# A sigmoid autoencoder on one core: the last chunks' logits in two sets of four banks, and the end of w ahead of the bias

## Chip, cores, metric

One NeuronCore of a Trainium2 chip. The metric is the device time of one execution in microseconds (us), the median of several runs.

## What is computed

```
x [1024, 10202] float32, w [10202, 32], b [32]
h = sigmoid(x @ w + b)        # [1024, 32]
y = sigmoid(h @ w.T)          # [1024, 10202]
```

x is read once and y is written once, 41.8 MB each; w is 1.3 MB.

## The kernel before, in words

The 1024 rows are 8 tiles of 128. A tile's 10202 columns are 80 blocks of 128, taken in 20 rounds of 4 blocks and in 5 chunks of 4 rounds (2048 columns; the last chunk has 2010). For a tile t and a chunk c:

- SyncE loads the chunk of x (`load`, L123), 1 MB, into one of ten slots (two tiles of five chunks). The loads of tile t+2 are issued when TensorE has turned the chunk of tile t in that slot (L128).
- TensorE turns (transposes) each round's four blocks into one of three PSUM banks `turn_ps` (`turn`, L312). VectorE copies the bank to SBUF (L241, for the last round L244 and L245).
- TensorE multiplies the turned blocks with w, 4 blocks side by side in four column groups of one bank `sum_ps` (`add`, L320). At the end of the tile VectorE copies the four partial sums (`copy_quarters`, L251), and one matmul adds them (`add_quarters`, L327) and leaves h before the sigmoid, repeated on four partition groups. ScalarE makes h of it, with the bias (`hidden`, L195).
- TensorE makes a chunk's logits (`decode`, L338): four matmuls of 32 rows by 512 columns into the four banks `logit_ps`. Each shows as two in the trace, so a chunk is x8. `decode` first waits until ScalarE has finished with the chunk before, as there is one set of banks.
- ScalarE makes the chunk's outputs (`probs`, L181): two sigmoids over two banks each. Between the two it issues the store of the chunk before (`store`, L170), 1 MB. A chunk of tiles 2 and up first waits until the store two tiles back has left its slot of y.

In the loop over the tiles the logits of two chunks of tile t-2 and three of tile t-1 stand between the turns and adds of tile t, so TensorE has other work while ScalarE empties `logit_ps`. After the last tile's adds nothing is left but logits: chunk 3 of tile 6, `add_quarters` of tile 7, chunk 4 of tile 6, and the five chunks of tile 7 (L381 to L387 of the kernel before). On ScalarE the matching order is `probs` of (6, 3), `hidden` of tile 7, `probs` of (6, 4), and those of tile 7 (L224 to L230).

PSUM has eight banks here: three `turn_ps`, one `sum_ps`, four `logit_ps`.

At the start w comes in as rows: SyncE issues four transfers of its first 8192 rows (`w_loads`, L132, 256 KB each, to 32 partitions each), and behind them ten chunks of x. ScalarE issues four tiny loads of the bias (L208), waits until GpSimd has zeroed the third part of `w_raw` (L151, `w_padded`), and then issues seven loads of the last 2010 rows of w (`w_end_loads`, L211): four with 15 rows of 4 KB, and three with a single row (4, 4 and 3.2 KB). VectorE transposes the three parts of w into `w_sb` (L260, the first waits for `w_loaded`, the third for `w_end_loaded`) and later into `w_cols` (L266). TensorE begins to turn when the first chunk of x has landed and GpSimd has built `ident` and `same_d` (`consts_ready`, the last instruction of L158).

Of the kernel before, what the change touches and what calls it, by code (L numbers as in the profile page):

```python
# [5 lines left out]
def rec_autoencoder(nc: bass.Bass, x: bass.AP, w: bass.AP, b: bass.AP, y: bass.AP):  # L6
# [11 lines left out]
    ROWS, V = x.shape  # L18
    D = w.shape[1]
    P = 128  # L20
    G = P // D
    TILES = ROWS // P
# [3 lines left out]
    ROUNDS = BLOCKS // ROUND  # L26
# [3 lines left out]
    CHUNKS = ROUNDS // CHUNK_ROUNDS  # L30
    BANK = 512
    TURN_BANKS = 3
    TURNED = 2 * CHUNK_ROUNDS
    PART = D * P
    PARTS = -(-V // PART)
    PART_BLOCKS = PART // P
    EVACS = 2
    LATE = 2
# [10 lines left out]
    with ctx:  # L49
        def sb(name, shape, dt=f32):  # L50
            return ctx.enter_context(nc.sbuf_tensor(name, shape, dt))

        def pb(name, shape):
            return ctx.enter_context(nc.psum_tensor(name, shape, f32))

        def sem(name):
            return ctx.enter_context(nc.semaphore(name))
# [7 lines left out]
        h_sb = sb("h_sb", [P, 2, P])  # L65
        bias = sb("bias", [P, 1])
# [6 lines left out]
        w_raw = y_sb[:, 2 * CHUNKS - 2:, :].rearrange("p a b -> p (a b)")[:, 0:PARTS * D * D].rearrange(  # L73
            "p (m j d) -> p m j d", j=D, d=D)

        turn_ps = [pb(f"turn_ps{i}", [P, BANK]) for i in range(TURN_BANKS)]
        sum_ps = pb("sum_ps", [P, BANK])
        logit_ps = pb("logit_ps", [P, G * BANK])

        w_padded = sem("w_padded")  # L80
# [4 lines left out]
        bias_loaded = sem("bias_loaded")  # L85
# [5 lines left out]
        round_copied = sem("round_copied")  # L91
# [3 lines left out]
        h_ready = sem("h_ready")  # L95
        logits_ready = sem("logits_ready")
        probs_ready = sem("probs_ready")
        stored = [sem(f"stored{i}") for i in range(2 * CHUNKS)]

        full = (PARTS - 1) * PART  # L100
        end_blocks = (V - full) // P
        end = full + end_blocks * P
        w_loads = [(w_raw[g * D:(g + 1) * D, 0:PARTS - 1, :, :].rearrange("p m j d -> p m (j d)"),
                    w[0:full, :].rearrange("(m i g j) d -> g i m (j d)", m=PARTS - 1, i=D, g=G)[g])
                   for g in range(G)]
        w_end_loads = [(w_raw[g * D:g * D + end_blocks, PARTS - 1, :, :].rearrange("p j d -> p (j d)"),
                        w[full:end, :].rearrange("(i g j) d -> g i (j d)", i=end_blocks, g=G)[g])
                       for g in range(G)]
        for g in range(G):
            n = min(D, V - end - g * D)  # L110
            if n > 0:
                at = g * D + end_blocks
                w_end_loads.append((w_raw[at:at + 1, PARTS - 1, 0:n, :].rearrange("p j d -> p (j d)"),
                                    w[end + g * D:end + g * D + n, :].rearrange("(o j) d -> o (j d)", o=1)))

        block = ctx.enter_context(nc.Block())

        @block.sync
        def _(sp):
            def load(t, parity, c):  # L120
                cols = chunk_cols(c)
                slot = parity * CHUNKS + c
                sp.dma_start(x_sb[:, slot, 0:cols.stop - cols.start],  # L123
                             x_tiles[t, :, cols]).then_inc(x_loaded[slot], 16)

            def tile_step(t, parity):
                for c in range(CHUNKS):
                    sp.wait_ge(round_turned, ROUNDS * t + (c + 1) * CHUNK_ROUNDS)  # L128
                    load(t + 2, parity, c)

            for to, rows in w_loads:
                sp.dma_start(to, rows).then_inc(w_loaded, 16)  # L132
            for t in range(2):
                for c in range(CHUNKS):
                    load(t, t, c)
            with sp.Fori(0, (TILES - 2) // 2) as i:
                for e in range(2):
                    tile_step(2 * i + e, e)
            for slot in range(2 * CHUNKS):
                sp.wait_ge(stored[slot], 16 * TILES // 2)  # L140
# [23 lines left out]
        @block.scalar  # L164
        def _(act):
            def store(t, parity, c):
                cols = chunk_cols(c)
                slot = parity * CHUNKS + c
                act.wait_ge(probs_ready, EVACS * (CHUNKS * t + c + 1))
                act.dma_start(y_tiles[t, :, cols],  # L170
                              y_sb[:, slot, 0:cols.stop - cols.start]).then_inc(stored[slot], 16)

            def probs(t, parity, c, uses):
                slot = parity * CHUNKS + c
                if uses is not None:
                    act.wait_ge(stored[slot], 16 * uses)
                act.wait_ge(logits_ready, CHUNKS * t + c + 1)  # L177
                cols = y_sb[:, slot, :].rearrange("p (k g j) -> p g k j", g=G, j=D)
                for e in range(EVACS):
                    per = G // EVACS  # L180
                    nc.scalar.activation(  # L181
                        cols[:, e * per:(e + 1) * per, :, :],
                        logit_ps[:, e * per * BANK:(e + 1) * per * BANK].rearrange(
                            "p (g k j) -> p g k j", g=per, j=D),
                        ACT.Sigmoid).then_inc(probs_ready, 1)
                    if e == 0 and (uses is not None or c or parity):

                        if c:
                            store(t, parity, c - 1)
                        else:  # L190
                            store(t - 1, 1 - parity, CHUNKS - 1)

            def hidden(t, parity):
                act.wait_ge(sum_ready, t + 1)
                nc.scalar.activation(h_sb[:, parity, :], sum_ps[:, P:2 * P], ACT.Sigmoid,  # L195
                                     bias=bias[:, 0:1]).then_inc(h_ready, 1)

            def tile_step(t, parity, late_uses, uses):
                for c in range(CHUNKS):
                    if c == 1:  # L200
                        hidden(t - 1, 1 - parity)
                    if c < LATE:
                        probs(t - 2, parity, CHUNKS - LATE + c, late_uses)
                    else:
                        probs(t - 1, 1 - parity, c - LATE, uses)

            for g in range(G):
                act.dma_start(bias[g * D:(g + 1) * D, 0:1], b.rearrange("(d o) -> d o", o=1)).then_inc(bias_loaded, 16)  # L208
            act.wait_ge(w_padded, 1)
            for to, rows in w_end_loads:  # L210
                act.dma_start(to, rows).then_inc(w_end_loaded, 16)  # L211
            act.wait_ge(consts_ready, 1)
            nc.scalar.activation(warm[0:1, 0:1], ident[0:1, 0:1], ACT.Sigmoid)  # L213
            act.wait_ge(bias_loaded, 16 * G)
            hidden(0, 0)
            for c in range(CHUNKS - LATE):
                probs(0, 0, c, None)
            tile_step(2, 0, None, None)
            tile_step(3, 1, None, 1)
            with act.Fori(0, (TILES - 4) // 2) as i:  # L220
                tile_step(2 * i + 4, 0, i + 1, i + 1)
                tile_step(2 * i + 5, 1, i + 1, i + 2)
            last = (TILES - 1) % 2
            probs(TILES - 2, 1 - last, CHUNKS - LATE, TILES // 2 - 1)  # L224
            hidden(TILES - 1, last)
            for c in range(CHUNKS - LATE + 1, CHUNKS):
                probs(TILES - 2, 1 - last, c, TILES // 2 - 1)
            for c in range(CHUNKS):
                probs(TILES - 1, last, c, TILES // 2 - 1)
            store(TILES - 1, last, CHUNKS - 1)  # L230

        @block.vector
# [64 lines left out]
        def _(pe):  # L297
# [29 lines left out]
                nc.tensor.matmul(sum_ps[:, P:2 * P], same_d[:, :], quarters[:, :],  # L327
                                 start=True, stop=True).then_inc(sum_ready, 1)

            def decode(t, parity, c, first):  # L330
                if c == 0:
                    pe.wait_ge(h_ready, t + 1)
                if not first:
                    pe.wait_ge(probs_ready, EVACS * (CHUNKS * t + c))
                for g in range(G):
                    at = slice(g * D, (g + 1) * D)
                    cols = w_cols[at, c * CHUNK_BLOCKS:(c + 1) * CHUNK_BLOCKS, :].rearrange("d k j -> d (k j)")
                    ins = nc.tensor.matmul(logit_ps[:, g * BANK:(g + 1) * BANK], h_sb[at, parity, :], cols,  # L338
                                           start=True, stop=True)
                ins.then_inc(logits_ready, 1)  # L340

# [32 lines left out]
            with pe.Fori(0, (TILES - 2) // 2) as i:  # L374
                for e in range(2):
                    t = 2 * i + 2 + e
# [3 lines left out]
                            decode(t - 1, 1 - e, c - LATE, False)  # L380
            last = (TILES - 1) % 2  # L381
            add(TILES - 1, last, CHUNKS - 1)
            decode(TILES - 2, 1 - last, CHUNKS - LATE, False)
            add_quarters(TILES - 1)
            decode(TILES - 2, 1 - last, CHUNKS - LATE + 1, False)
            for c in range(CHUNKS):
                decode(TILES - 1, last, c, False)  # L387


# [21 lines left out]
```

## Time and profile before

| | |
|---|---|
| median of 3 runs | 215.75 us (215.69 to 215.90) |
| the profiled execution, its time | 215.16 us |
| its span, first to last instruction | 213.3 us |
| busy: TensorE matmul, VectorE, ScalarE | 175.3, 113.2, 81.9 us |
| DMA traffic | 85.06 MB, mean 399 GB/s |
| TensorE's granted clock, mean | 0.931 |

The profiled execution lies 0.59 us below the median of the runs and is 1.86 us longer than its own span. A busy share is an average over three stages: a start without TensorE, a long middle, and a tail with only logits, sigmoids and stores.

### The profile page before, as it was taken

To read this page: it belongs to the slowest core of one execution; us is meant where nothing else is said; L and a number is where in the kernel's file an instruction comes from. 1 tells how busy PE (TensorE), PEld (TensorE's weight loads), DVE (VectorE), ACT (ScalarE), POOL (GpSimd) and SP (SyncE) were. 2 spreads that over 40 slices of the span, in tenths; PEclk is the share of its full clock that TensorE was granted. 3 is DMA by queue.
4 is the path that set the end of the run, shared out by engine and by line. 5 is a ranking of instruction groups with operands and counts; after the bars stand their busy time and mean duration, and the time that the engine had idled before them with its cause. 6 is when DMAs were issued, how large, how long until landed. Compare 5 with 4: busy or idle time off the path is not lost.

```text
span 213.3 us, 5610 instructions
## 1 busy us (share of the span) xinstructions
PE 175.3 (82%) x2256; PEld 118.3 (55%) x2256; DVE 113.2 (53%) x182; ACT 81.9 (38%) x90; POOL 3.0 (1%) x12
## 2 busy tenths in 40 slices
PE   0059877899999999999999999999999998356430
PEld 0057666657676776676676677767766764010000
DVE  0339899966764675467556746664665562000000
ACT  0200000035543553454355435444545453743450
POOL 5000000000000000000000000000000000000000
PEclk9999999999999999999999999999999999755555
DMA  6999999999999999999999999999999999999567
GB/s 149 274 365 424 421 419 420 424 414 422 426 425 424 420 424 427 419 425 419 432 422 430 422 425 429 422 433 419 433 422 430 420 415 416 418 416 383 227 287 308
DMA packets 12170, 85.06 MB, mean 399 GB/s; under 512 B 1599, under 2 KB 1599, under 8 KB 3966
## 3 DMA queue, kind: packets, MB, share of 16 engines
q1 hardware_dynamic: 6080, 42.84, 49.7%
q10 hardware_dynamic: 6078, 42.05, 47.5%
q8 instruction: 9, 0.15, 0.3%
q14 instruction: 3, 0.02, 0.0%
HBM read 43.09 MB, written 41.79 MB: 398 GB/s over the span
## 4 chain that ended last, share of the span: by engine, by line
PE 75%; issue 6%; ACT 5%; DMA 5%; DVE 5%; SPq 1%; ACTq 0%; DVEq 0%
PE turn_ps L312 34%; PE logit_ps L338 23%; PE sum_ps L320 17%; ACT y_sb L181 5%; DMA x_sb<-in_r_x_dram 5%; DVE turned L241 4%; SPq L132 1%; DVE w_sb L260 1%; PE sum_ps L327 1%; DVE w_cols L266 0%; ACTq L170 0%; DVE turned L245 0%; DVEq L239 0%; ACTq L177 0%; ACTq L220 0%
## 5 line engine op out<-in xcount | busy, mean ns | idle before, releaser
L241 DVE COPY turned<-turn_ps 128x512 f32<-128x512 f32 x152 | 94.6, 683 | 54.9 <-PE turn_ps L312 54.8
L181 ACT ACTIVATE y_sb<-logit_ps 128x1024 f32<-128x1024 f32 x80 | 77.6, 1022 | 87.4 <-PE logit_ps L338 87.4
L312 PE MATMUL turn_ps<-ident,x_sb 128*128 128x128 f32 (+1 forms) x640 | 86.8, 283 | 16.8 <-DMA x_sb<-in_r_x_dram 13.0
L312 PEld LDWEIGHTS turn_ps<-ident,x_sb 128*128 128x128 f32 (+1 forms) x640 | 70.0, 143 | 46.4 <-issue 35.1
L338 PE MATMUL logit_ps<-w_cols,h_sb 32*128 32x512 f32 x320 | 50.9, 708 | 13.4 <-ACT y_sb L181 13.4
L320 PE MATMUL sum_ps<-turned,w_sb 128*32 128x128 f32 (+1 forms) x1280 | 43.3, 276 | 0.5 <-ACT h_sb L195 0.5
L320 PEld LDWEIGHTS sum_ps<-turned,w_sb 128*32 128x32 f32 (+1 forms) x1280 | 32.5, 109 | 11.5 <-ACT h_sb L195 5.3
L338 PEld LDWEIGHTS logit_ps<-w_cols,h_sb 32*128 32x128 f32 x320 | 13.5, 198 | 27.5 <-ACT y_sb L181 18.0
L195 ACT ACTIVATE h_sb<-sum_ps,bias 128x128 f32<-128x128 f32 x8 | 2.9, 368 | 32.8 <-PE sum_ps L327 32.8
L260 DVE STREAM_TRANSPOSE w_sb<-y_sb 128x1024 f32<-128x1024 f32 x3 | 6.1, 2048 | 9.0 <-DMA y_sb<-in_L_rec_w_dram 9.0
L266 DVE STREAM_TRANSPOSE w_cols<-y_sb 128x1024 f32<-128x1024 f32 x3 | 5.9, 1973 | 0.0
L244 DVE COPY turned<-turn_ps 128x384 f32<-128x384 f32 x8 | 4.4, 550 | 0.0
L213 ACT ACT_TABLE_LOAD x1 | 1.3, 1283 | 5.9 <-issue 5.9
L251 DVE COPY quarters<-sum_ps 128x128 f32<-128x128 f32 x8 | 2.3, 292 | 2.3 <-PE sum_ps L320 2.0
L327 PE MATMUL sum_ps<-quarters,same_d 128*128 128x128 f32 x16 | 3.2, 281 | 0.0
L327 PEld LDWEIGHTS sum_ps<-quarters,same_d 128*128 128x128 f32 x16 | 2.4, 191 | 0.8 <-issue 0.8
L245 DVE COPY turned<-turn_ps 90x128 f32<-90x128 f32 x8 | 2.2, 278 | 0.0
L158 POOL TENSOR_SCALAR_AFFINE_SELECT same_d<-same_d 128x128 f32<-128x128 f32 x4 | 1.2, 308 | 0.6
L151 POOL MEMSET y_sb<- 128x1024 f32 x1 | 1.0, 951 | 0.3 <-POOLq L400 0.3
L153 POOL TENSOR_SCALAR_AFFINE_SELECT ident<-ident 128x128 f32<-128x128 f32 x1 | 0.3, 292 | 0.2 <-POOL ident L152 0.2
L213 ACT ACTIVATE warm<-ident 1x1 f32<-1x1 f32 x1 | 0.2, 202 | 0.0
L155 POOL MEMSET same_d<- 128x128 f32 x1 | 0.2, 204 | 0.1
(5 smaller groups left out, 0.6 us busy)
## 6 DMA issues: line engine op xcount, KB each, us to landing
x_sb<-in_r_x_dram SPq DMA_DIRECT2D x32, 1024.0 KB, 21.8
out_dram<-y_sb ACTq DMA_DIRECT2D x32, 1024.0 KB, 17.4
x_sb<-in_r_x_dram SPq DMA_DIRECT2D x8, 1005.0 KB, 24.1
out_dram<-y_sb ACTq DMA_DIRECT2D x8, 1005.0 KB, 17.2
y_sb<-in_L_rec_w_dram SPq DMA_DIRECT2D x4, 256.0 KB, 5.0
y_sb<-in_L_rec_w_dram ACTq DMA_DIRECT2D x4, 60.0 KB
bias<-in_L_rec_b_dram ACTq DMA_DIRECT2D x4, 0.1 KB, 4.7
y_sb<-in_L_rec_w_dram ACTq DMA_DIRECT2D x2, 4.0 KB
```

The lines of the kernel that those rows point to most:

```text
L181: nc.scalar.activation(cols[:, e * per:(e + 1) * per, :, :], logit_ps[:, e * per * BANK:(e + 1) * per * BANK].rearrange("p (g k j) -> p g ...
L195: nc.scalar.activation(h_sb[:, parity, :], sum_ps[:, P:2 * P], ACT.Sigmoid, bias=bias[:, 0:1]).then_inc(h_ready, 1)
L241: nc.vector.tensor_copy(turned[:, slot, :], bank[:, :]).then_inc(round_copied, 1)
L244: nc.vector.tensor_copy(turned[:, slot, 0:whole], bank[:, 0:whole])
L245: nc.vector.tensor_copy(turned[0:LAST, slot, whole:], bank[0:LAST, whole:]).then_inc(round_copied, 1)
L251: nc.vector.tensor_copy(quarters[:, :], sum_ps[:, 0:P]).then_inc(quarters_copied, 1)
L260: nc.vector.transpose(w_sb[:, blocks, :].rearrange("p i d -> p d i"), w_raw[:, m, :, :].rearrange("p j d -> p d j")).then_inc(w_rows_ready, 1)
L266: nc.vector.transpose(w_cols[:, blocks, :].rearrange("p i j -> p j i"), w_raw[:, m, :, :]).then_inc(w_cols_ready, 1)
L312: ins = nc.tensor.transpose(bank[0:n, j * P:(j + 1) * P], x_sb[:, slot, at:at + n], ident[:, :])
L320: ins = nc.tensor.matmul(sum_ps[j * D:(j + 1) * D, 0:P], w_sb[0:n, ROUND * r + j, :], turned[0:n, (parity * ROUNDS + r) % TURNED, j * P:(j ...
L327: nc.tensor.matmul(sum_ps[:, P:2 * P], same_d[:, :], quarters[:, :], start=True, stop=True).then_inc(sum_ready, 1)
L338: ins = nc.tensor.matmul(logit_ps[:, g * BANK:(g + 1) * BANK], h_sb[at, parity, :], cols, start=True, stop=True)
```

## The change

- `turn_ps` and `sum_ps` become parts of one tensor `work_ps` of four banks. The last chunks' logits alternate between `logit_ps` and `work_ps`: (6, 3) in `logit_ps`, (6, 4) in `work_ps`, (7, 0) in `logit_ps`, (7, 1) in `work_ps`, and so on.
- `decode` of tile 7 waits for the `probs` of two chunks back in place of one (`behind=1`). `decode` of (6, 4) has no wait on `probs` and waits for VectorE's last copy out of `turn_ps` and for h of tile 7, which has read `sum_ps`.
- On ScalarE `hidden` of tile 7 goes ahead of `probs` of (6, 3).
- The end of w comes in five transfers in place of seven: two of 16 rows of 4 KB (the sixteenth row is one of the former single rows), two of 15 rows, one single row of 3.2 KB. ScalarE issues them ahead of the bias loads. SyncE's order is as it was, with w first.

```diff
+        work_ps = pb("work_ps", [P, (TURN_BANKS + 1) * BANK])
+        turn_ps = [work_ps[:, i * BANK:(i + 1) * BANK] for i in range(TURN_BANKS)]
+        sum_ps = work_ps[:, TURN_BANKS * BANK:]
...
+        two = 2 * D
+        pieces = w[full:V - (V - full) % two, :].rearrange("(a r) d -> a (r d)", r=two)
+        w_end_loads = [(w_raw[g * D:g * D + end_blocks + 1, PARTS - 1, :, :].rearrange("p j d -> p (j d)"),
+                        pieces[::2, g * D * D:(g + 1) * D * D]) for g in range(2)]
+        w_end_loads += [(w_raw[g * D:g * D + end_blocks, PARTS - 1, :, :].rearrange("p j d -> p (j d)"),
+                         w[full:end, :].rearrange("(i g j) d -> g i (j d)", i=end_blocks, g=G)[g])
+                        for g in range(2, G)]
+        n = V - end - two
+        at = two + end_blocks
+        w_end_loads.append((w_raw[at:at + 1, PARTS - 1, 0:n, :].rearrange("p j d -> p (j d)"),
+                            w[V - n:V, :].rearrange("(o j) d -> o (j d)", o=1)))
...
-            for g in range(G):
-                act.dma_start(bias[g * D:(g + 1) * D, 0:1], b.rearrange("(d o) -> d o", o=1)).then_inc(bias_loaded, 16)
             act.wait_ge(w_padded, 1)
             for to, rows in w_end_loads:
                 act.dma_start(to, rows).then_inc(w_end_loaded, 16)
+            for g in range(G):
+                act.dma_start(bias[g * D:(g + 1) * D, 0:1], b.rearrange("(d o) -> d o", o=1)).then_inc(bias_loaded, 16)
...
-            probs(TILES - 2, 1 - last, CHUNKS - LATE, TILES // 2 - 1)
             hidden(TILES - 1, last)
-            for c in range(CHUNKS - LATE + 1, CHUNKS):
-                probs(TILES - 2, 1 - last, c, TILES // 2 - 1)
+            probs(TILES - 2, 1 - last, CHUNKS - 2, TILES // 2 - 1)
+            probs(TILES - 2, 1 - last, CHUNKS - 1, TILES // 2 - 1, work_ps)
             for c in range(CHUNKS):
-                probs(TILES - 1, last, c, TILES // 2 - 1)
+                probs(TILES - 1, last, c, TILES // 2 - 1, work_ps if c % 2 else logit_ps)
...
-            def decode(t, parity, c, first):
+            def decode(t, parity, c, first, logits=logit_ps, behind=0):
                 if c == 0:
                     pe.wait_ge(h_ready, t + 1)
                 if not first:
-                    pe.wait_ge(probs_ready, EVACS * (CHUNKS * t + c))
+                    pe.wait_ge(probs_ready, EVACS * (CHUNKS * t + c - behind))
...
-            decode(TILES - 2, 1 - last, CHUNKS - LATE, False)
+            decode(TILES - 2, 1 - last, CHUNKS - 2, False)
             add_quarters(TILES - 1)
-            decode(TILES - 2, 1 - last, CHUNKS - LATE + 1, False)
+            pe.wait_ge(round_copied, ROUNDS * TILES)
+            pe.wait_ge(h_ready, TILES)
+            decode(TILES - 2, 1 - last, CHUNKS - 1, True, work_ps)
             for c in range(CHUNKS):
-                decode(TILES - 1, last, c, False)
+                decode(TILES - 1, last, c, False, work_ps if c % 2 else logit_ps, 1)
```

## Rows read from the trace of the kernel before

**Rows 1.** The page: DMA share and traffic in 40 slices of the span.
```profile
DMA  6999999999999999999999999999999999999567
GB/s 149 274 365 424 421 419 420 424 414 422 426 425 424 420 424 427 419 425 419 432 422 430 422 425 429 422 433 419 433 422 430 420 415 416 418 416 383 227 287 308
```

**Rows 2.** Windows from the middle to the end: from:to, length, engines, clock, DMA share, GB/s.
```profile
100.00:120.00 20.00, 20.00 (x277) 13.72 (x277) 11.85 (x21) 9.13 (x11) 0.00 (x0) 1.00 1.01 426
187.00:189.50 2.50, 2.09 (x8) 0.55 (x8) 0.00 (x0) 0.18 (x1) 0.00 (x0) 0.50 1.01 416
197.00:213.30 16.30, 4.78 (x20) 1.03 (x16) 0.00 (x0) 5.81 (x6) 0.00 (x0) 0.50 0.67 276
201.59:202.27 0.68, 0.22 (x4) 0.00 (x0) 0.00 (x0) 0.33 (x1) 0.00 (x0) 0.50 0.06 24
```

**Rows 3.** Timeline of the last chunk (7, 4): start, duration, engine, line.
```profile
203.93 2.09 PE L338 MATMUL logit_ps<-w_cols,h_sb 32*128 32x512 f32 x8 [2.12 <-ACT y_sb L181]
206.15 1.02 ACT L181 ACTIVATE y_sb<-logit_ps 128x1024 f32<-128x1024 f32 x1 [2.27 <-PE logit_ps L338]
...
208.12 0.34 ACTq L170 DMA_DIRECT2D out_dram<-y_sb  x1
```

**Rows 4.** Issue to landing, us: stores issued at 170.00, 189.34, 201.97, 206.17, 208.12.
```profile
out_dram<-y_sb ACTq DMA_DIRECT2D x1, 1005.0 KB, 17.5
out_dram<-y_sb ACTq DMA_DIRECT2D x1, 1005.0 KB, 10.9
out_dram<-y_sb ACTq DMA_DIRECT2D x1, 1024.0 KB, 5.9
out_dram<-y_sb ACTq DMA_DIRECT2D x1, 1024.0 KB, 4.2
out_dram<-y_sb ACTq DMA_DIRECT2D x1, 1005.0 KB, 4.8
```

**Rows 5.** Timeline where the tail begins: logits (6, 3), the sum, two activations.
```profile
180.01 1.14 PE L338 MATMUL logit_ps<-w_cols,h_sb 32*128 32x512 f32 x8 [1.04 <-ACT y_sb L181]
...
181.08 0.49 PE L327 MATMUL sum_ps<-quarters,same_d 128*128 128x128 f32 x2
181.28 1.02 ACT L181 ACTIVATE y_sb<-logit_ps 128x1024 f32<-128x1024 f32 x1 [1.32 <-PE logit_ps L338]
...
183.10 0.37 ACT L195 ACTIVATE h_sb<-sum_ps,bias 128x128 f32<-128x128 f32 x1
```

**Rows 6.** Timeline of the start.
```profile
0.74 0.95 POOL L151 MEMSET y_sb<- 128x1024 f32 x1 [0.29 <-POOLq L400]
0.75 1.81 SPq L132 DMA_DIRECT2D y_sb<-in_L_rec_w_dram  x4
0.75 1.85 ACTq L208 DMA_DIRECT2D bias<-in_L_rec_b_dram  x4
...
2.64 3.22 ACTq L211 DMA_DIRECT2D y_sb<-in_L_rec_w_dram  x7
...
5.89 1.28 ACT L213 ACT_TABLE_LOAD   x1 [5.89 <-issue]
...
8.95 2.00 DVE L260 STREAM_TRANSPOSE w_sb<-y_sb 128x1024 f32<-128x1024 f32 x1 [8.95 <-DMA y_sb<-in_L_rec_w_dram]
...
13.04 5.66 PE L312 MATMUL turn_ps<-ident,x_sb 128*128 128x128 f32 x32 [13.04 <-DMA x_sb<-in_r_x_dram]
14.17 0.69 DVE L241 COPY turned<-turn_ps 128x512 f32<-128x512 f32 x1 [3.21 <-PE turn_ps L312]
```

**Rows 7.** Windows of the start, columns as in rows 2.
```profile
5.33:8.90 3.57, 0.00 (x0) 0.00 (x0) 0.00 (x0) 1.49 (x2) 0.00 (x0) 1.00 0.97 263
8.90:13.00 4.10, 0.00 (x0) 0.00 (x0) 2.00 (x1) 0.00 (x0) 0.00 (x0) 1.00 1.03 301
13.00:20.00 7.00, 6.96 (x67) 6.30 (x68) 5.37 (x9) 0.00 (x0) 0.00 (x0) 1.00 1.01 416
```

**Rows 8.** The page: a DMA queue, and issues by line with KB each.
```profile
q8 instruction: 9, 0.15, 0.3%
...
y_sb<-in_L_rec_w_dram ACTq DMA_DIRECT2D x4, 60.0 KB
```

More of the change, by code:

```diff
@@ L74, in rec_autoencoder @@
             "p (m j d) -> p m j d", j=D, d=D)
-        turn_ps = [pb(f"turn_ps{i}", [P, BANK]) for i in range(TURN_BANKS)]
-        sum_ps = pb("sum_ps", [P, BANK])
+        work_ps = pb("work_ps", [P, (TURN_BANKS + 1) * BANK])
+        turn_ps = [work_ps[:, i * BANK:(i + 1) * BANK] for i in range(TURN_BANKS)]
+        sum_ps = work_ps[:, TURN_BANKS * BANK:]
         logit_ps = pb("logit_ps", [P, G * BANK])
@@ L105, in rec_autoencoder @@
                    for g in range(G)]
-        w_end_loads = [(w_raw[g * D:g * D + end_blocks, PARTS - 1, :, :].rearrange("p j d -> p (j d)"),
-                        w[full:end, :].rearrange("(i g j) d -> g i (j d)", i=end_blocks, g=G)[g])
-                       for g in range(G)]
-        for g in range(G):
[L110 to L114, printed above, removed]
+        two = 2 * D
[7 more added lines that the diff above has]
+        at = two + end_blocks
+        assert 0 < n <= D
+        w_end_loads.append((w_raw[at:at + 1, PARTS - 1, 0:n, :].rearrange("p j d -> p (j d)"),
+                            w[V - n:V, :].rearrange("(o j) d -> o (j d)", o=1)))
         block = ctx.enter_context(nc.Block())
@@ L171, in store, with probs @@
                               y_sb[:, slot, 0:cols.stop - cols.start]).then_inc(stored[slot], 16)
-            def probs(t, parity, c, uses):
+            def probs(t, parity, c, uses, logits=logit_ps):
                 slot = parity * CHUNKS + c
@@ L182, in probs @@
                         cols[:, e * per:(e + 1) * per, :, :],
-                        logit_ps[:, e * per * BANK:(e + 1) * per * BANK].rearrange(
+                        logits[:, e * per * BANK:(e + 1) * per * BANK].rearrange(
                             "p (g k j) -> p g k j", g=per, j=D),
@@ L205, in tile_step @@
                         probs(t - 1, 1 - parity, c - LATE, uses)
-            for g in range(G):
-                act.dma_start(bias[g * D:(g + 1) * D, 0:1], b.rearrange("(d o) -> d o", o=1)).then_inc(bias_loaded, 16)
             act.wait_ge(w_padded, 1)
@@ L337, in decode @@
                     cols = w_cols[at, c * CHUNK_BLOCKS:(c + 1) * CHUNK_BLOCKS, :].rearrange("d k j -> d (k j)")
-                    ins = nc.tensor.matmul(logit_ps[:, g * BANK:(g + 1) * BANK], h_sb[at, parity, :], cols,
+                    ins = nc.tensor.matmul(logits[:, g * BANK:(g + 1) * BANK], h_sb[at, parity, :], cols,
                                            start=True, stop=True)
```

## The prediction

> **What bounds the kernel now.** I read the traffic line of the page first, as the kernel moves 85 MB and computes little. From the fourth slice to the thirty-sixth the DMA share is 9 and the traffic 414 to 433 GB/s [rows 1]. In the middle TensorE is busy without a gap as well, at the full clock [rows 2]: each alone would hold the pace. They are not tied to each other there, because loads and stores are far ahead or behind: a store issued at 170.00 lands 17.5 us later [rows 4]. So the DMA engines enter the tail with a backlog.
>
> Then the tail. The chain of waits there is a ring without overlap: logits of a chunk 2.09 us, at granted clock 0.50, the lower of the two levels (1.2 GHz), then two sigmoids, then the next logits [rows 2, 3]. The next logits would start at 208.1, so a chunk takes 4.2 us. By that view the change has a large prize. The window from 197 to the end has a DMA share of 0.67 and 276 GB/s [rows 2], which seems to agree: the stores wait for ScalarE.
>
> The third view speaks against it. I add issue and time to landing of single stores [rows 4]: 189.34 + 10.9 = 200.24, 201.97 + 5.9 = 207.87, 206.17 + 4.2 = 210.37, 208.12 + 4.8 = 212.92. There are five stores from the first to the last of these, so (212.92 - 200.24) / 5 = 2.54 us for each, and 2.5 and 2.55 us for the last two steps, although they were issued 4.2 and 1.95 us apart. A landing follows the landing before it and not the issue. What is busy between the stores? In the dip from 201.59 to 202.27 the share is 0.06, one engine of sixteen, with 24 GB/s [rows 2]. A store's sixteenth is 64 KB; in 2.54 us that is 25.8 GB/s, the pace of one engine that never rests (426 / 16 = 26.6 in the middle). So fifteen engines catch up with ScalarE and idle, and **one engine lags**, has a backlog up to the last store, and sets the end: 212.9, and 0.4 us later the span ends. That the low average is a wait of all engines is the trap of the 276.
>
> A rule beside it: the Trainium skill, "DMA: Bandwidth & Descriptors", section "Latency and other measured facts", says that of the sixteen engines numbers 7 and 15 are usually slower in traces, with a guess at a cause in the GpSimd path. The trace agrees that one is slower, with no DMA from GpSimd.
>
> **The tail, part by part.** Removed: the wait of each `decode` for the `probs` just before it. New order: the sum ends at about 181.5 (181.08 + 0.49), `hidden` 0.37 us later, 181.9, instead of 183.47 [rows 5]. `probs` of (6, 3) loses its place and starts at 181.9 in place of 181.28; it takes 1.95 us (two sigmoids of 1.02 that overlap a little), so to 183.9. Beside it run the logits of (6, 4) in `work_ps`, 1.14 us at the full clock or 2.09 at the lower [rows 3, 5], to 184.0 at the latest. Its added waits are for VectorE's last copy, long done, and for h; nothing but the logits of tile 7 is queued behind them. Then both engines alternate: ScalarE 1.95 us a chunk, TensorE 2.09 at the lower clock, so I take 2.2 with the hand-over. `probs` of (7, 0) starts at about 186.2, that of (7, 4) at 195.0, and the last store is issued at 197.0 and not at 208.1: **11 us earlier**. The wait for y's slot does not bite: the last chunk needs the store issued at 170.00, landed at 187.5 [rows 4], 7.5 us before.
>
> What does it bring? The lagging engine has had work all the time, so earlier stores only make its queue longer. After the landing at 200.24 it owes five more sixteenths: 200.24 + 5 x 2.54 = 212.9, as now. I cost the tail at **0**. Its cover is this engine's backlog; were it gone, the end would be set by the other engines (first rival).
>
> **The start, part by part.** ScalarE now waits for the memset's end at 1.69 (0.74 + 0.95) before its first issue, and an issue takes 0.46 us (1.85 / 4, 3.22 / 7) [rows 6]. Five for w: 1.7 to 4.0. Four for the bias: to 5.85. The table load stood at 5.89, so nothing moves: the two issues that are saved, 0.92 us, pay for the 0.95 us that the bias issues no longer fill. The bias lands some 3 us later, which the first `hidden`, after a whole tile, covers. GpSimd's and SyncE's queues are as they were.
>
> What moves is where w's end meets other traffic: now from 2.64 on, beside x; then from 1.7 on, beside w. The third part of w has a whole tile's time. The first part is landed at 8.95, its transpose ends at 10.95, and VectorE's next work comes at 14.17: 3.2 us of cover [rows 6]. If all 251 KB went ahead of w at 263 GB/s [rows 7], that is under 1.0 us: hidden. For the first chunk of x the bytes ahead are the same, 1 MB and 0.25 MB. The engines are busy at 97% and more through the start but carry only 263 and 301 GB/s against 416 after it [rows 7]. Bounds for the change in that: the best is that x's stretch 8.90 to 13.00 runs at 416, 4.10 x (1 - 301 / 416) = 1.1 us less; the worst is the same amount more, if w's end disturbs w as much again as it disturbed x. The bytes are equal and only their neighbours change, so I take **0**, and 1.1 each way for the range.
>
> Sum: 0 + 0. The profiled execution would stay at 213.3 us of span and 215.16 of time; by the median it is 215.75. I say **215.8**. About 0.2%, 0.43 us, is what a measurement of this kernel can tell from no change.
>
> **Rivals.**
>
> 1. *The lagging engine isn't the bound*, because its lag is small or it keeps up once the others are busy. For it: the last store was issued at 208.12, so with the shortest of the landings, 4.2 us [rows 4], even engines without backlog could not be done before 212.3, and the lag shows only 0.6 us beyond that. Against it: 2.5 us steps that ignore the issues. Its time: from 197 there are 276 x 16.3 = 4.50 MB to move; at 416 GB/s that takes 10.8 us, to 207.8. To this the 0.4 us behind the last landing and, as instruction loads fall on single engines (9 took 0.3% of 16 x 213.3 us, so 1.1 us each [rows 8]), 1.1 us. That is 209.3 in place of 213.3, 4.0 us less: **211.7**. Chance 0.22.
>
> 2. *The start gets shorter* because w's end no longer shares x's time: up to 1.1 us, which the lagging engine keeps to its end, having work throughout. **214.7**. Chance 0.20. For it: the 301 GB/s. Against: the cause may lie in x or w itself.
>
> 3. *Slower: the start of the lagging engine gets longer.* A transfer of 60.0 KB is 15 rows of 4 KB [rows 8], on fifteen engines of sixteen if a row goes to one. Two of the four now have 16 rows. If the engine without a row is the one that lags, it gets 8 KB more: at 416 / 16 GB/s 0.3 us, at 263 / 16 0.5 us, to which w's end adds what it disturbs in w, some 0.3. In all 0.8: **216.5**. It decides if that engine is the laggard; then the cost is paid in full, since it never idles. Chance 0.20.
> The Trainium skill, same page, section "Why a DMA increments its semaphore by 16 and not by 1", says that a transfer runs on the largest number of engines up to 16 that divides the row counts, the lowest-numbered ones. By that engine 15 now has none of w's end and would get 8 KB, an estimate of 0.3 us at the page's 27 GiB/s; no row here names an engine.
>
> 4. *No measurable change*, the forecast: chance 0.38.
>
> **Numbers.** Faster by over 0.2%: 0.22 + 0.20, 0.42. Within: 0.38. Slower: 0.20. To hold 8 of 10 the range must take in rival 1, so 211.6 to 216.7; the forecast's own range is 215.3 to 216.2.
>
> **What would show it.** After the change the last store should be issued near 197, the period of a tail chunk be 2.0 to 2.3 us, and the five last stores still land 2.5 us apart up to about 212.9, with a stretch before the end in which the share is 0.06. If instead traffic stays above 400 GB/s until 208 and stops at once, rival 1 holds. TensorE's first matmul at 12 instead of 13.04 speaks for rival 2, and landings that are all later by the same half microsecond for rival 3. I am wrong in the main step if the tail's landings move with their issues.

## The result, and the profile after

| | before | after |
|---|---|---|
| median of 9 runs each, us | 215.75 (215.43 to 216.12) | 215.06 (214.42 to 215.40) |
| ratio | | 0.9962, 95% interval 0.9949 to 0.9975 |
| the profiled execution: time, span | 215.16, 213.3 | 215.40, 213.6 |

The change makes the kernel 0.38% faster by the ratio, 0.7 us by the medians. That is little, but the interval of the ratio leaves out 1. The forecast was no measurable change, at 215.8 in a range from 215.3 to 216.2. The two profiled executions stand the other way round: the one of before is faster than its nine runs, the one of after as slow as the slowest of its own. Their spans don't show the gain, so its size comes from the medians and the profile says where things happen.

The page after, DMA share and traffic in 40 slices:

```profile
DMA  6999999999999999999999999999999999999970
GB/s 158 249 414 424 419 422 421 419 417 420 427 425 420 423 425 426 420 422 424 430 423 427 426 424 430 423 430 423 431 420 431 415 419 421 420 413 420 417 293 21
```

Against [rows 1] the third slice rises from 365 to 414. At the end the traffic stays full up to the thirty-eighth slice, and the last one has 21 GB/s. Windows of the tail, columns as in [rows 2]:

```profile
187.00:189.50 2.50, 1.81 (x16) 0.31 (x8) 0.00 (x0) 2.50 (x4) 0.00 (x0) 1.00 1.01 413
197.00:205.00 8.00, 0.00 (x0) 0.00 (x0) 0.00 (x0) 0.00 (x0) 0.00 (x0) 0.50 1.01 417
205.00:208.00 3.00, 0.00 (x0) 0.00 (x0) 0.00 (x0) 0.00 (x0) 0.00 (x0) 0.50 0.56 231
208.00:213.60 5.60, 0.00 (x0) 0.00 (x0) 0.00 (x0) 0.00 (x0) 0.00 (x0) 0.50 0.05 22
```

All compute is over by 194. Fifteen engines are nearly all done at 208. After that the share is 0.05, less than one engine in sixteen (0.0625), for 5.6 us. Before, that engine's rest was only seen in dips, as in the fourth row of [rows 2]. The timeline of the tail, where the logits of a chunk now run beside the sigmoids of the one before:

```profile
188.22 1.11 ACT L187 ACTIVATE y_sb<-logit_ps 128x1024 f32<-128x1024 f32 x1
188.44 0.34 ACTq L176 DMA_DIRECT2D out_dram<-y_sb  x1
188.46 0.31 PEld L344 LDWEIGHTS work_ps<-w_cols,h_sb 32*128 32x128 f32 x8 [1.52 <-ACT y_sb L187]
188.47 1.14 PE L344 MATMUL work_ps<-w_cols,h_sb 32*128 32x512 f32 x8 [0.69 <-ACT y_sb L187]
189.13 1.12 ACT L187 ACTIVATE y_sb<-logit_ps 128x1024 f32<-128x1024 f32 x1
190.03 1.13 ACT L187 ACTIVATE y_sb<-work_ps 128x1024 f32<-128x1024 f32 x1
190.28 0.34 ACTq L176 DMA_DIRECT2D out_dram<-y_sb  x1
...
193.94 0.34 ACTq L176 DMA_DIRECT2D out_dram<-y_sb  x1
```

A chunk takes 1.83 us (192.11 to 193.94, issue to issue) in place of 4.2, and the last store is issued at 193.94 in place of 208.12, 14 us earlier. ScalarE is the bound of this stage and has no gap. TensorE kept the full clock to the end of its work, with 1.14 us for a chunk's logits, which I had not counted on.

And what became of the 14 us? Issue to landing of the stores issued at 184.78, 190.28, 192.11 and 193.94:

```profile
out_dram<-y_sb ACTq DMA_DIRECT2D x1, 1005.0 KB, 15.8
out_dram<-y_sb ACTq DMA_DIRECT2D x1, 1024.0 KB, 17.9
out_dram<-y_sb ACTq DMA_DIRECT2D x1, 1024.0 KB, 18.6
out_dram<-y_sb ACTq DMA_DIRECT2D x1, 1005.0 KB, 19.2
```

They land at 200.6, 208.2, 210.7 and 213.1: the same store (6, 4) at 200.2 before and 200.6 now, and 2.5 us from there for each of the five that follow, as in [rows 4]. The time from issue to landing of the last store grew from 4.8 to 19.2 us. All of the 14 us went into waiting for one engine.

The traces also keep one completion for each engine of each transfer. By them the other fifteen engines had landed (7, 4) at 212.51 in the kernel before and the last one at 212.87. So the old tail stood only 0.4 us behind the lagging engine: the end had two bounds close together. In the changed kernel the other fifteen are done at 208.98 and the last at 213.14.

At the start, timeline and windows after, against [rows 6] and [rows 7]:

```profile
0.75 1.81 SPq L138 DMA_DIRECT2D y_sb<-in_L_rec_w_dram  x4
...
1.73 2.24 ACTq L215 DMA_DIRECT2D y_sb<-in_L_rec_w_dram  x5
...
4.00 2.05 ACTq L217 DMA_DIRECT2D bias<-in_L_rec_b_dram  x4
6.08 1.28 ACT L219 ACT_TABLE_LOAD   x1 [6.08 <-issue]
...
8.80 2.01 DVE L265 STREAM_TRANSPOSE w_sb<-y_sb 128x1024 f32<-128x1024 f32 x1 [8.80 <-DMA y_sb<-in_L_rec_w_dram]
12.36 4.03 PEld L317 LDWEIGHTS work_ps<-ident,x_sb 128*128 128x128 f32 x24 [12.36 <-issue]
12.39 5.43 PE L317 MATMUL work_ps<-ident,x_sb 128*128 128x128 f32 x32 [12.39 <-DMA x_sb<-in_r_x_dram]
```
```profile
2.60:5.33 2.73, 0.00 (x0) 0.00 (x0) 0.00 (x0) 0.00 (x0) 1.26 (x5) 1.00 1.03 234
5.33:8.90 3.57, 0.00 (x0) 0.00 (x0) 0.10 (x1) 1.49 (x2) 0.00 (x0) 1.00 1.05 241
8.90:13.00 4.10, 0.61 (x3) 0.64 (x4) 1.91 (x1) 0.00 (x0) 0.00 (x0) 1.00 1.01 350
```

The first chunk of x lands 0.65 us sooner (13.04 to 12.39), and from 8.90 to 13.00 the traffic is 350 GB/s and not 301, while from 5.33 to 8.90 it is 241 and not 263. w itself is not later (8.80 for 8.95) although its end now runs beside it, and by the completions the last piece of w's end lands at 11.45 in place of 14.02.

### The profile page after: what moved, and what is told of

It is laid out like the page before. It is cut to its first block, busy times and chain, and to the rows that moved or that the text cites. A ratio compares the mean times of both kernels' runs of the same rounds, so it can differ in the third digit from the quotient of the medians.

```text
span 213.6 us, 5609 instructions
## 1 busy us (share of the span) xinstructions
PE 169.8 (79%) x2256; PEld 117.0 (55%) x2256; DVE 113.1 (53%) x182; ACT 81.2 (38%) x90; POOL 3.0 (1%) x12
## 2 busy tenths in 40 slices
DMA packets 12170, 85.06 MB, mean 398 GB/s; under 512 B 1599, under 2 KB 1599, under 8 KB 3966
## 4 chain that ended last, share of the span: by engine, by line
PE 69%; issue 6%; DVE 5%; DMA 5%; ACT 5%; SPq 1%; ACTq 0%; DVEq 0%
PE work_ps L317 34%; PE logit_ps L344 17%; PE work_ps L325 17%; DMA x_sb<-in_r_x_dram 5%; ACT y_sb L187 4%; DVE turned L246 4%; PE work_ps L332 1%; SPq L138 1%; DVE w_sb L265 1%; ACTq L176 0%; DVE w_cols L271 0%; DVE turned L250 0%; DVEq L244 0%; ACTq L226 0%; ACT h_sb L201 0%
## 5 line engine op out<-in xcount | busy, mean ns | idle before, releaser
L246 DVE COPY turned<-work_ps 128x512 f32<-128x512 f32 x152 | 94.5, 683 | 54.3 <-PE work_ps L317 54.3
L187 ACT ACTIVATE y_sb<-logit_ps 128x1024 f32<-128x1024 f32 x74 | 72.0, 1030 | 73.2 <-PE logit_ps L344 73.2
L317 PE MATMUL work_ps<-ident,x_sb 128*128 128x128 f32 (+1 forms) x640 | 86.6, 282 | 16.2 <-DMA x_sb<-in_r_x_dram 12.4
L317 PEld LDWEIGHTS work_ps<-ident,x_sb 128*128 128x128 f32 (+1 forms) x640 | 69.7, 143 | 45.8 <-issue 34.5
L344 PE MATMUL logit_ps<-w_cols,h_sb 32*128 32x512 f32 x296 | 42.2, 639 | 3.1 <-ACT y_sb L187 3.1
L325 PE MATMUL work_ps<-turned,w_sb 128*32 128x128 f32 (+1 forms) x1280 | 43.2, 276 | 0.5 <-ACT h_sb L201 0.5
L325 PEld LDWEIGHTS work_ps<-turned,w_sb 128*32 128x32 f32 (+1 forms) x1280 | 32.5, 109 | 11.5 <-ACT h_sb L201 5.3
L187 ACT ACTIVATE y_sb<-work_ps 128x1024 f32<-128x1024 f32 x6 | 6.0, 1089 | 0.0
L344 PE MATMUL work_ps<-w_cols,h_sb 32*128 32x512 f32 x24 | 3.4, 638 | 1.8 <-ACT y_sb L187 1.3
L249 DVE COPY turned<-work_ps 128x384 f32<-128x384 f32 x8 | 4.4, 547 | 0.0
```

Of the source, the lines that this page charges most:

```text
L187: nc.scalar.activation(cols[:, e * per:(e + 1) * per, :, :], logits[:, e * per * BANK:(e + 1) * per * BANK].rearrange("p (g k j) -> p g k ...
L246: nc.vector.tensor_copy(turned[:, slot, :], bank[:, :]).then_inc(round_copied, 1)
L249: nc.vector.tensor_copy(turned[:, slot, 0:whole], bank[:, 0:whole])
L317: ins = nc.tensor.transpose(bank[0:n, j * P:(j + 1) * P], x_sb[:, slot, at:at + n], ident[:, :])
L325: ins = nc.tensor.matmul(sum_ps[j * D:(j + 1) * D, 0:P], w_sb[0:n, ROUND * r + j, :], turned[0:n, (parity * ROUNDS + r) % TURNED, j * P:(j ...
L344: ins = nc.tensor.matmul(logits[:, g * BANK:(g + 1) * BANK], h_sb[at, parity, :], cols, start=True, stop=True)
```

## The experiments

All changes are to one of the two kernels, and every ratio is to the kernel before, timed beside the run. The medians of the kernel before were 215.70 to 215.79 there. Pieces of code are cut to the lines that matter (`...`).

**1 and 2. Tail or start.** The kernel before with one of the two halves of the change: the tail's two sets of banks and its order, or the five transfers ahead of the bias.

```diff
# tail only: after, without its two edits of the start
-        w_end_loads = [(w_raw[g * D:g * D + end_blocks + 1, PARTS - 1, :, :].rearrange("p j d -> p (j d)"),
-                        pieces[::2, g * D * D:(g + 1) * D * D]) for g in range(2)]
...
+            for g in range(G):
+                act.dma_start(bias[g * D:(g + 1) * D, 0:1], b.rearrange("(d o) -> d o", o=1)).then_inc(bias_loaded, 16)
             act.wait_ge(w_padded, 1)
# start only: before, with these two edits the other way round
```

> The kernel before with the tail of the change alone (two sets of four banks, hidden ahead), w and bias as before. Theory: one of the sixteen DMA engines lags and sets the end, so the last store is issued near 197 and the time hardly moves: 215.75, at most 0.5 us less (the 212.3 that the old tail itself needs stood close behind the 212.9). Rival (all engines wait for ScalarE): about 4 us less, 211.7.

> The kernel before with the start of the change alone: five transfers for the end of w, ahead of the bias; the tail as before. The measured gain of the whole, 0.7 us, is as large as the earlier first matmul (12.39 for 13.04). If the start carries the gain: 215.1. If the gain comes from the tail: 215.75.

Tail only: 215.73 us, ratio 0.9997 (0.9984 to 1.0009). Start only: 215.11, ratio 0.9965 (0.9954 to 0.9977), which is the whole gain. The page of the tail-only kernel:

```profile
DMA  6999999999999999999999999999999999999960
GB/s 154 272 358 414 427 421 416 428 409 425 425 425 421 423 424 426 417 425 428 423 428 422 428 423 428 424 428 425 426 426 426 424 415 419 417 414 420 415 272 21
```

The tail is the new one (the last store is issued at 194.48) and ends in 21 GB/s, while the third slice has 358 as before. The last store is issued 13.6 us earlier than before, and by itself that is worth nothing that can be told from noise, 0.35 us at most by the interval.

**3 and 4. Spare one engine.** If one engine lags, give it less. On the changed kernel, the stores of (7, 3) and (7, 4) in two transfers, of 120 and 8 rows; and as a control in two of 64.

```diff
-                act.dma_start(y_tiles[t, :, cols],
-                              y_sb[:, slot, 0:cols.stop - cols.start]).then_inc(stored[slot], 16)
+                parts = ((0, 120), (120, P)) if isinstance(t, int) and t == TILES - 1 and c in (3, 4) else ((0, P),)
+                for lo, hi in parts:
+                    act.dma_start(y_tiles[t, lo:hi, cols],
+                                  y_sb[lo:hi, slot, 0:cols.stop - cols.start]).then_inc(stored[slot], 16)
```

The piece shows the run of 120 and 8; the control has `((0, 64), (64, P))`. SyncE's wait at the end counts the added transfers (not shown, in 8 and 12 as well).

> The changed kernel, with the stores of (7, 3) and (7, 4) each as one transfer of rows 0 to 119 and one of rows 120 to 127. By the page's split rule the first runs on engines 0 to 14 and the second on 0 to 7, so engine 15 has no part in them. Theory: if 15 is the one that lags, it is done 2 x 2.54 = 5.1 us sooner, at about 208, and the others end it near 209.4: 211.4 us, 3.7 less than the changed kernel. If another engine lags: 215 to 215.5. If the lag isn't one engine's: no change.

> Control of the run before it: the same two stores, each as two transfers of 64 rows, which by the split rule use all sixteen engines. Theory: as the changed kernel, 215.1 (within 0.4). If merely splitting a store were the gain, this shows it as well.

Both missed. Rows 120 and 8: 218.28 us, ratio 1.0115 (1.0091 to 1.0139). Halves: 217.36, ratio 1.0072 (1.0054 to 1.0089). The control costs 2.3 us, so another split of the rows costs by itself, and the time of the first can't be read as it was meant. Its completions can. The lagging engine ends both parts of each of the two stores, at 213.92 and 214.25 and at 216.71 and 217.00, so it has rows of the 120 and of the 8. By the split rule that the prediction cites engine 15 has neither, and it is not the one. The control's cost falls on the lagging engine ahead of the split stores: it lands (7, 1) and (7, 2), which are whole, 3.85 and 3.73 us after the store before, where the changed kernel has 2.5. Why stays open.

**8. The last store on seven engines.** On the changed kernel, for the store of (7, 4) alone:

```diff
# as in 3 and 4, with
+                parts = ((0, 119), (119, P)) if isinstance(t, int) and t == TILES - 1 and c == 4 else ((0, P),)
```

> The changed kernel with the store of (7, 4) as one transfer of rows 0 to 118 (by the page's rule on engines 0 to 6, 17 rows each) and one of rows 119 to 127 (engines 0 to 8, one row each). The run with rows 0 to 119 ended on an engine that moved nine rows of each of the last stores, so one of 0 to 7. If it is 7: it moves 1 row in place of 8, 2.2 us less, and engines 0 to 6 with 18 rows set the end: 213 to 214.5. If it is one of 0 to 6: ten rows more, 218.3. If all engines were equally late, also 218.

218.18 us, ratio 1.0111 (1.0091 to 1.0131). That is 3.12 us above the changed kernel; ten rows more at 0.31 us are 3.1. No cost of splitting hides in it as in the control: the lagging engine lands the four stores before at 202.81, 205.34, 207.86 and 210.37, still 2.5 us apart. The windows of this run at its end:

```profile
205.00:208.00 3.00, 0.00 (x0) 0.00 (x0) 0.00 (x0) 0.00 (x0) 0.00 (x0) 0.50 0.46 191
208.00:209.80 1.80, 0.00 (x0) 0.00 (x0) 0.00 (x0) 0.00 (x0) 0.00 (x0) 0.50 0.29 121
209.80:210.30 0.50, 0.00 (x0) 0.00 (x0) 0.00 (x0) 0.00 (x0) 0.00 (x0) 0.50 0.20 80
210.40:215.40 5.00, 0.00 (x0) 0.00 (x0) 0.00 (x0) 0.00 (x0) 0.00 (x0) 0.50 0.06 26
```

At 26 GB/s a row of 8040 bytes takes 0.31 us. The shares go down in steps: about seven engines at 0.46 of sixteen, then fewer, and from 210.4 one alone for 5 us. Seven engines got the same 18 rows. By the completions six of them were done by 211.02, and the seventh at 215.62 and 215.92, nearly 5 us later. So the lag belongs to one engine, and it is one of the seven.

**12. Is it the first engine?** On the changed kernel the store of (7, 4) as 112 rows and sixteen single rows:

```diff
# as in 3 and 4, with
+                parts = (((0, 112),) + tuple((i, i + 1) for i in range(112, P))) if isinstance(t, int) and t == TILES - 1 and c == 4 else ((0, P),)
```

> The changed kernel with the store of (7, 4) as one transfer of 112 rows (7 for each engine) and sixteen of a single row, by the page's rule all on engine 0: 23 rows there in place of 8. The run on seven engines puts the lagging one among 0 to 6. If it is 0: 15 rows of about 0.31 us more, 219.7. If it is one of 1 to 6: it has one row less, and engine 0, some 5 us ahead, stays within that: 214.8 to 215.3.

214.74 us, ratio 0.9951 (0.9935 to 0.9967). It isn't the engine of the single rows: fifteen more rows there cost nothing, as it was so far ahead. The completions show that engine at work: from 207.72 to 210.18 single rows land one after the other, 0.31 us apart, and the lagging engine lands its share at 212.56. A row less for the lagging one agrees with the 0.3 us less, but the intervals of this run and of the changed kernel overlap.

That the engine is one of 1 to 6 rests on the split rule that the prediction cites, which gives the engines their numbers. The traces show how many engines a transfer takes, and not which. The packets of the page agree with the rule, one more for each engine's completion: 12170 in the changed kernel and in 8 (7 + 9 engines for 16), 12184 in 3, 12202 in 4, 12186 in 12. Which of the six was not tried.

**Slower, or only with more to do?** An engine can also be behind because something else falls on it. Instruction loads do: the first one, at 25.1 us in the changed kernel, sets one engine back by 1.0 us against the next (0.12 us at 24.5, 1.12 us at 28.0). But between 90.3 and 186.4 us there is no instruction load, and there the lag of the last engine on the stores grows all the same, from 0.15 us at 102 to 3.04 us at 164, though each engine has 8 of a store's 128 rows. In the kernel before it grows from 0.5 to 3.0 us in the same stretch. So this engine is slower, by 4 to 5%, while loads and stores run together. Some time after only stores are left the lag stops growing: it is 4.0 to 4.2 us behind the next engine for each of the last nine stores of the changed kernel.

**5, 6 and 10. What in the start.** On the kernel before: the order alone, the packing alone, and the order with the first transfer of w's end held back to its old time.

```diff
# 5: order alone
-            for g in range(G):
-                act.dma_start(bias[g * D:(g + 1) * D, 0:1], b.rearrange("(d o) -> d o", o=1)).then_inc(bias_loaded, 16)
             act.wait_ge(w_padded, 1)
             for to, rows in w_end_loads:
                 act.dma_start(to, rows).then_inc(w_end_loaded, 16)
+            for g in range(G):
+                act.dma_start(bias[g * D:(g + 1) * D, 0:1], b.rearrange("(d o) -> d o", o=1)).then_inc(bias_loaded, 16)
# 6: the packing alone, with the bias ahead as before
+        w_end_loads = [(w_raw[g * D:g * D + end_blocks + 1, PARTS - 1, :, :].rearrange("p j d -> p (j d)"),
+                        pieces[::2, g * D * D:(g + 1) * D * D]) for g in range(2)]
# 10: as 5, and in front of the loop over w_end_loads
+            act.wait_ge(pool_step, 3)
```

> The kernel before with one thing: the seven transfers of w's end are issued ahead of the bias loads. If the order carries the gain of the start: 215.1, first matmul near 12.4. If the packing does: 215.8.

> The kernel before with the other thing: w's end in five transfers for seven, behind the bias loads as before. If the order carries the gain: 215.8, first matmul near 13.0. If the packing does: 215.1. If each gives half: 215.4 here and in the run before it.

> The order alone (seven transfers ahead of the bias), but the first of them is held until GpSimd's third step is done, near 2.65, when it was issued before. If the gain comes from w's end being under way earlier, beside w: lost, 215.7. If it comes from the tiny bias loads being out of w's way: kept, 214.7.

Order alone: 214.65 us, ratio 0.9951 (0.9935 to 0.9966), more than the 215.1 expected. Five transfers alone: 215.74, ratio 1.0006 (0.9990 to 1.0022). Held: 215.46, ratio 0.9989 (0.9975 to 1.0004). So it is the order, the packing alone shows no gain, and of the order mostly the earlier time counts: with w's end issued at 2.71 and the bias behind it, three quarters of the gain of the order are gone. What stays, 0.2 to 0.3 us, its interval doesn't tell from nothing. The windows of the order alone, and then of the held one:

```profile
2.60:5.33 2.73, 0.00 (x0) 0.00 (x0) 0.00 (x0) 0.00 (x0) 1.25 (x5) 1.00 1.01 254
5.33:8.90 3.57, 0.00 (x0) 0.00 (x0) 0.53 (x1) 1.49 (x2) 0.00 (x0) 1.00 1.05 280
8.90:13.00 4.10, 1.10 (x6) 1.13 (x7) 1.49 (x1) 0.00 (x0) 0.00 (x0) 1.00 1.02 360
```
```profile
2.60:5.33 2.73, 0.00 (x0) 0.00 (x0) 0.00 (x0) 0.00 (x0) 1.26 (x5) 1.00 1.05 240
5.33:8.90 3.57, 0.00 (x0) 0.00 (x0) 0.98 (x1) 1.49 (x2) 0.00 (x0) 1.00 1.03 287
8.90:13.00 4.10, 0.59 (x3) 0.62 (x4) 1.01 (x1) 0.00 (x0) 0.00 (x0) 1.00 1.03 279
```

With w's end early the stretch behind w runs at 360 GB/s, with it late at 279. That w's end costs less beside w than beside x is a reading of these windows, and was not shown by itself; the run shows the effect of the earlier time. The first matmul is no measure of it: 12.41 in the held run is as early as in the changed kernel (12.39), and the time is 0.4 us longer.

**7, 9 and 11. Other starts.** w's first rows on both queues (on the changed kernel); the order and the new tail with seven transfers; w's end issued by SyncE behind the first chunk of x (on the kernel before).

```diff
# 7
-            for to, rows in w_loads:            # SyncE
+            for to, rows in w_loads[0:2]:       # SyncE
+            for to, rows in w_loads[2:4]:       # ScalarE, ahead of w's end
# 9: after, with w_end_loads as in before
-                        pieces[::2, g * D * D:(g + 1) * D * D]) for g in range(2)]
# 11: before, with w_end_loads issued by SyncE
                     load(t, t, c)
+                    if (t, c) == (0, 0):
+                        sp.wait_ge(w_padded, 1)
+                        for to, rows in w_end_loads:
+                            sp.dma_start(to, rows).then_inc(w_end_loaded, 16)
```

> The changed kernel with w's first 8192 rows on both queues: two transfers from SyncE, two from ScalarE, so that transfers to partitions 0 to 63 and to 64 to 127 run at the same time. Theory: the start is slow (240 GB/s from 2.6 to 8.9) because all engines write the same 32 partitions at a time, and a shorter start goes to the end in full, as the lagging engine never idles: w landed by 6.5 to 7.5 in place of 8.8 and a time of 213.0 to 214.2. If the slowness is of w's 4 KB rows whatever the partitions: 215.1, as the changed kernel.

> The changed kernel with seven transfers for w's end in place of five (order and tail of the change, without its packing). If the new tail is worth nothing because one engine lags: as the order alone, 214.65 (within 0.3). If the packing costs what the two starts differ by, this is 0.4 faster than the changed kernel. If the tail begins to pay once the start is shorter: under 214.2.

> The kernel before with w's end issued by SyncE behind the first chunk of x, so that it is beside neither w nor the first chunk. The first matmul should come near 11.5 to 12. If the gain of the start is a shorter total for the lagging engine: 214.7 to 215.4 by how much the later chunks are disturbed; if only the first chunk's landing counts, with the old tail near behind: 214.5. If disturbance just moves: 215.7.

Two queues: 215.19 us, ratio 0.9979 (0.9968 to 0.9990), a miss. w did land at 7.22, but then x was slower, so nothing was gained on the changed kernel:

```profile
2.60:5.33 2.73, 0.00 (x0) 0.00 (x0) 0.00 (x0) 0.00 (x0) 1.26 (x5) 1.00 0.98 302
5.33:8.90 3.57, 0.00 (x0) 0.00 (x0) 1.68 (x1) 1.49 (x2) 0.00 (x0) 1.00 1.04 257
8.90:13.00 4.10, 0.43 (x2) 0.46 (x3) 0.33 (x1) 0.00 (x0) 0.00 (x0) 1.00 1.02 288
```

Behind the first x: 215.50, ratio 0.9991 (0.9979 to 1.0004), not told from nothing, with the first matmul at 12.28 and not by 12. Order and tail: 215.01, ratio 0.9964 (0.9952 to 0.9977), the same as the changed kernel and 0.36 us above the order alone, a little outside the 0.3 expected. Their intervals overlap, so whether the new tail costs some tenths there is open. Whether the packing costs something is open: with the old tail, five transfers (215.11) look slower than seven (214.65), with the new tail they don't. No version was found that is clearly ahead of the changed kernel; the two at 0.9951 overlap it.

**A measure of the starts.** Is it how much traffic the start carries? I add up the three windows to 13.00 (for the kernel before 2.73 x 228 + 3.57 x 263 + 4.10 x 301, so 2.80 MB), and set the medians beside it:

| | MB from 2.60 to 13.00 | us |
|---|---|---|
| five only | 2.73 | 215.74 |
| tail only | 2.75 | 215.73 |
| behind the first x | 2.76 | 215.50 |
| before | 2.80 | 215.75 |
| held | 2.82 | 215.46 |
| two queues | 2.92 | 215.19 |
| after | 2.93 | 215.06 |
| start only | 2.97 | 215.11 |
| order and tail | 3.02 | 215.01 |
| order only | 3.17 | 214.65 |

From 2.80 to 3.17 MB is 0.37 MB, 0.9 us at 416 GB/s, and the time falls by 1.1 us. Old and new tails stand mixed among these rows. But each MB figure is from one profiled execution. The six kernels that share the start of the changed one (after, start only, 3, 4, 8 and 12) have 2.87 to 3.10 MB, so single figures stray by 0.2 MB. The table parts early from late starts and orders nothing within either group. The landing of the sixth chunk of x, by the last of its completions, goes the same way: 25.31 us before, 25.01 held, 24.46 after, 24.14 with the order alone.

## Why the prediction was right and wrong

- **What bounds the kernel**: right. One of sixteen engines lags and sets the end. The landings after are 2.5 us apart with issues 1.8 us apart, and at the end one engine is alone for 4.2 us by the completions. In the kernel before it was the bound by 0.4 us only. The run on seven engines charged its extra rows in full.
- **The tail is worth 0**: right. It gained 14 us of issue time and 0.9997 in time. Its working was off in size: 11 us earlier was forecast, by 2.09 us at the lower clock and 2.2 a chunk, where the full clock held and 1.83 was measured. That changed nothing, as it was covered.
- **The start is worth 0**: this is the step that failed. I wrote that "the bytes are equal and only their neighbours change, so I take 0". The neighbours, or the earlier time that comes with them, are the effect. The term measures 0.7 us (0.9965 for the start alone), inside the bound of 1.1 each way, and it took the time out of the forecast's range. I had the window that priced w's end beside x (301 GB/s against 416) and none that priced it beside w, and took the middle of the bounds without a reason for the two to cancel. The runs show that they don't: w was landed at 8.80 for 8.95, its end at 11.45 for 14.02, and x's stretch ran at 350 GB/s. With w's end held back to its old time most of the gain was gone (0.9989).
- **Bounds and cover**: the issue times of ScalarE came out nearly as worked out (bias from 4.00, table load at 6.08 for 5.89), and w was not late. By the completions the bias was all landed at 14.66 in place of 7.98, 6.7 us later and not some 3, and the first `hidden` covered that too.
- **Rival 2** (the start gets shorter, 214.7, chance 0.20) is what happened, at 0.6 of its size. **Rival 1** (211.7) fell with the tail alone. Its remark that the lag shows only little beyond the old tail was true (0.4 us). **Rival 3** rested on the lagging engine being the one without a row of w's end; the packing alone shows no price of 0.8 us (1.0006, at most 1.0022), and the runs 3 and 8 exclude engine 15.
- The Trainium skill, "DMA: Bandwidth & Descriptors", section "Why a DMA increments its semaphore by 16 and not by 1", has the split rule that the prediction cites. The runs agree with it in the number of engines: seven for 119 rows. The other section cited, "Latency and other measured facts" of the same page of the Trainium skill, has numbers 7 and 15 as usually the slower ones. Here, with the engines numbered by the split rule, the measurement says one of 1 to 6.

## What to carry to other kernels

When a DMA-bound kernel shows a low average rate in its tail, add issue and landing of the last transfers: equal steps that ignore the issues mean that one engine is behind, and then faster compute ahead of it is worth nothing. What was saved in the start, taken at the landing of the sixth chunk of x, came out about whole here: 0.85 us and 0.7 in time for the change, 1.17 and 1.1 for the order alone. Order transfers by what they run beside and not only by when they are needed: in this kernel a transfer to a few partitions was better put beside another of its kind than beside the first wide one. A first landing is a poor measure of such an order, and the bytes carried from one execution are a rough one. The median decides.

## What the hardware showed that I had not expected

- One engine of sixteen is 4 to 5% slower than the others while loads and stores run together (its lag grows by 2.9 us from 102 to 164 us, by 2.5 in the kernel before), and not in the last 25 us, with stores alone. By the split rule it is neither the first nor engine 7 or 15. At the end it is 4.2 us behind the next one.
- An instruction load sets one engine back by 1.0 us (from 0.12 to 1.12 us behind the next).
- Splitting the last two stores in halves of 64 rows costs 2.3 us with no byte more.
- In the tail of the changed kernel TensorE kept the full clock, with a chunk's logits in 1.14 us, and the granted clock fell to 0.50 at 192.8, 1.3 us after the last logits. In the kernel before it fell at 183.8, during the logits of (6, 4), which came after a wait of 1.7 us for ScalarE, and from then on a chunk's logits took 2.09 us.
- ScalarE's activation of 128x1024 goes from 1.04 us at 182.8 to 1.17 at 192.7 where it runs without gaps, in the record, while the starts stay 0.90 to 0.91 us apart. Before, with gaps, it is 1.02.
